# Laying the softmax shift of a head into its score operand: masked product on VectorE or two row transfers

## The edit

Before, VectorE splits the turned values, lays them out over 64 partitions times ten tiles and multiplies by a mask that leaves each tile's row in place. Now it copies the turned values once, and two transfers from the SyncE queue write ten partitions each into one partition of Q2. The split into high and low part is made by GpSimd ahead of the turn. The last links of GpSimd's chain stand one step later, VectorE's drain one step earlier, the residual additions at other steps, and ScalarE's small exponentials behind its row exponentials. In the SyncE queue the last transfer of a shift stands ahead of the loads of the first experts, which before were issued once the scores of the sixth head were done.

```diff
--- before.py
+++ after.py
@@ -141,7 +141,7 @@
         row_sum = place("row_sum", [P, T], F32, r_w + 24192)
         row_log = place("row_log", [P, T], F32, r_w + 24256)
         row_exp = place("row_exp", [P, T], F32, r_w + 24320)
-        tile_mask = place("tile_mask", [P, T], F32, r_w + 24384)
+        row_shift = place("row_shift", [P, T], F32, r_w + 24384)
 
         bias_raw = place("bias_raw", [2 * NE, 2 * D], F32, r_w + 24512)
         res_stage = place("res_stage", [P, 2, D], F32, r_w + 28608)
@@ -520,14 +520,25 @@
                         sp.wait_ge(s_resadd, t)
                         sp.dma_start(res_dram[cols(v), :], res_stage[0:rows(v), v % 2, :]).then_inc(s_resout[v % 2], 16)
 
+            def place_shift(h):
+
+                wait_drained(sp, ("turn", h))
+                for part, p0 in ((0, DH), (1, 96)):
+                    sp.dma_start(stack(h)[DH + part:DH + part + 1, Q2, :].bitcast(F32), row_parts[p0:p0 + T, :]).then_inc(s_shift, 16)
+
             for h in range(1, NH):
                 if h >= 3:
                     wait_filled(sp, last_scores(h - 3))
                 load_stack(h)
                 if h == 2:
+                    place_shift(0)
                     load_biases()
+                    place_shift(1)
                 if h in (3, 4):
                     residuals(5 * (h - 3), 5 * (h - 2))
+                if h >= 3:
+                    place_shift(h - 1)
+            place_shift(NH - 1)
 
             def load_expert(e):
                 sp.dma_start(experts[:, e * EXPERT:(e + 1) * EXPERT], w_experts[e]).then_inc(s_raw[e], 16)
@@ -658,12 +669,11 @@
                     ins.then_inc(s_lse, 1)
                     return
                 chain(ins)
-                pool.wait_ge(s_shift, h)
-                for c in (DH, 96):
-                    last = pool.tensor_tensor(neg_shift[:, c:c + T], row_neg[:, :], row_log[:, :], ALU.subtract)
-                    if c == DH:
-                        chain(last)
-                last.then_inc(s_neg, 1)
+                chain(pool.tensor_tensor(row_shift[:, :], row_neg[:, :], row_log[:, :], ALU.subtract))
+                pool.wait_ge(s_shift, 32 * h)
+                chain(pool.tensor_copy(neg_shift[:, DH:DH + T].bitcast(F32R), row_shift[:, :]))
+                pool.tensor_tensor(neg_shift[:, 96:96 + T].bitcast(F32R), row_shift[:, :], neg_shift[:, DH:DH + T], ALU.subtract) \
+                    .then_inc(s_neg, 1)
                 pool.wait_ge(s_neg, h + 1)
 
             links = [0]
@@ -720,8 +730,8 @@
                     context_hi(i, 2 * h)
                 if j == 6 and h:
                     context_hi(i, 2 * h - 1)
-                if h + 1 < NH and 12 <= j <= 15:
-                    row_sums(i, h + 1, j - 11)
+                if h + 1 < NH and 13 <= j <= 16:
+                    row_sums(i, h + 1, j - 12)
                 if j == 1 and 1 <= h <= NH - 3:
                     wait_filled(pool, last_scores(h - 1))
                     pool.wait_ge(s_phi, i + 1)
@@ -730,8 +740,8 @@
                     clear_biases(i)
                 if 8 <= i < 24 and i % 2 == 0:
                     split_biases((i - 8) // 2)
-                if h in (1, 2) and j in (5, 8, 11, 15, 17):
-                    add_residual(5 * (h - 1) + (5, 8, 11, 15, 17).index(j))
+                if h in (1, 2) and j in (2, 4, 7, 9, 11):
+                    add_residual(5 * (h - 1) + (2, 4, 7, 9, 11).index(j))
                 if h == 3 and 6 <= j < 10:
                     split_output_weights(j - 6)
                 if h == 3 and 15 <= j < 19:
@@ -1009,7 +1019,7 @@
                 h, c, t = halves(i)
                 st = stack(h)
                 if i % (2 * T) == 0:
-                    pe.wait_ge(s_shift, h + 1)
+                    pe.wait_ge(s_shift, 32 * (h + 1))
                 if i == 0:
                     wait_drained(pe, ("v", T - 2))
                 o_ = begin(("ST", i))
@@ -1333,11 +1343,11 @@
                 act.activation(pr[0:r, i % DEEP, 0:w], o_[0:r, at0:at1], ACT.Exp).then_inc(drained["S"], 1)
                 if i >= 13 and j in (3, 13):
                     context_low((i - 13) // T)
-                if 12 <= j <= 15 and h + 1 < NH:
-                    sums_exp(h + 1, j - 12)
                 if i:
                     for piece in rows_at(i - 1):
                         row_exps(*piece)
+                if 12 <= j <= 15 and h + 1 < NH:
+                    sums_exp(h + 1, j - 12)
                 if i >= STEPS - T:
                     if i == STEPS - T:
                         act.wait_ge(s_x1, 16 * T)
@@ -1733,7 +1743,6 @@
             step(dve.memset(piece_neg[:, :, :, :], 0.0))
             step(dve.memset(piece_sum[:, :, :, :], 1.0))
             step(dve.memset(neg_shift[:, :], 0.0))
-            step(dve.tensor_tensor(tile_mask[:, :], ident[:, DH:DH + T], ident[:, 96:96 + T], ALU.add))
 
 
             def row_maximum(h, a, c):
@@ -1768,30 +1777,22 @@
                     ins.then_inc(s_lse, 1)
                     return
                 step(ins)
+                step(dve.tensor_tensor(row_shift[:, :], row_neg[:, :], row_log[:, :], ALU.subtract))
+                step(dve.tensor_copy(neg_shift[:, DH:DH + T].bitcast(F32R), row_shift[:, :]))
+                dve.tensor_tensor(neg_shift[:, 96:96 + T].bitcast(F32R), row_shift[:, :], neg_shift[:, DH:DH + T], ALU.subtract) \
+                   .then_inc(s_neg, 1)
+
+            def shift_rows(h):
+
+                o_ = wait_filled(dve, ("turn", h))
                 if h:
-                    dve.wait_ge(s_shift, h)
-                step(dve.tensor_tensor(neg_shift[:, DH:DH + T], row_neg[:, :], row_log[:, :], ALU.subtract))
-                dve.tensor_tensor(neg_shift[:, 96:96 + T], row_neg[:, :], row_log[:, :], ALU.subtract).then_inc(s_neg, 1)
-
-            def rows_to_stack(h, key):
-
-                o_ = wait_filled(dve, key)
-                parts = row_parts[DH:P, :]
-                step(dve.tensor_copy(parts.bitcast(F32R), o_[DH:P, 0:P]))
-                dve.tensor_tensor(row_parts[96:P, :], o_[96:P, 0:P], row_parts[96:P, :], ALU.subtract) \
-                   .then_inc(drained[jobs[key][0]], 1)
-                wait_drained(dve, key)
-                return dve.tensor_tensor(stack(h)[DH:P, Q2, :].rearrange("p (t q) -> p t q", t=T),
-                                         parts.unsqueeze(1).to_broadcast([DH, T, P]),
-                                         tile_mask[DH:P, :].unsqueeze(2).to_broadcast([DH, T, P]), ALU.mult)
-
-            def shift(h):
-                rows_to_stack(h, ("turn", h)).then_inc(s_shift, 1)
+                    dve.wait_ge(s_shift, 32 * h)
+                dve.tensor_copy(row_parts[DH:P, :], o_[DH:P, 0:P]).then_inc(drained[jobs[("turn", h)][0]], 1)
 
             for t in range(T):
                 r = rows(t)
                 if t == T - 1:
-                    shift(0)
+                    shift_rows(0)
                 o_ = wait_filled(dve, ("v", t))
                 dve.tensor_tensor(val_f[0:r, t, :, DH:2 * DH], o_[0:r, 0:D].rearrange("p (h d) -> p h d", h=NH),
                                   row_c[0:r, 0, :].rearrange("p (h d) -> p h d", h=NH), ALU.add) \
@@ -1829,14 +1830,14 @@
                     row_maximum(*piece)
                 if i >= LAG - 1:
                     prob_lo(i - LAG + 1)
+                if j == 17 and h + 1 < NH:
+                    shift_rows(h + 1)
                 if j == 11 and h + 1 < NH:
                     row_sums(h + 1, 0)
                 if j in (15, 17):
                     context(2 * h, j - 15)
                 if j in (5, 7) and h:
                     context(2 * h - 1, j - 5)
-                if j == 18 and h + 1 < NH:
-                    shift(h + 1)
             for i in range(STEPS - LAG + 1, STEPS):
                 prob_lo(i)
```

## What the kernel has to compute

```python
q = (x @ Wq + bq).reshape(B, S, NH, dh)
k = (x @ Wk + bk).reshape(B, S, NH, dh)
v = (x @ Wv + bv).reshape(B, S, NH, dh)
scores = jnp.einsum('bqhd,bkhd->bhqk', q, k) / sqrt(dh)
attn = jax.nn.softmax(scores, axis=-1)
ctx = jnp.einsum('bhqk,bkhd->bqhd', attn, v).reshape(B, S, D)
```

## Baseline

| | |
|---|---|
| median of 3 runs | 1086.6 us (1084.5 to 1087.27) |
| profiled execution | 1084.16 us, span 1082.1 us, mean granted clock 0.95 |
| busy over the span | PE 88%, DVE 68%, ACT 37%, POOL 35% |
| 705 to 750 us, one head | PE 38.21, DVE 40.06, ACT 29.73, POOL 33.58 us busy of 45, granted clock 0.96 |

### Profiler output for the unedited kernel

How to read it: one execution, slowest core, us unless ns; L and a number is a source line. 1 busy time by engine, 2 the same in 40 slices (tenths; PEclk the granted TensorE clock), 3 DMA queues, 4 the chain that set the end, 5 groups by cost and what they waited for, 6 DMA issues and landing times.

```text
span 1082.1 us, 14864 instructions
## 1 busy us (share of the span) xinstructions
PE 947.5 (88%) x5037; PEld 741.0 (68%) x5037; DVE 738.8 (68%) x1315; ACT 401.3 (37%) x733; POOL 373.6 (35%) x425
## 2 busy tenths in 40 slices
PE   2979999999999999899789788887989889975993
PEld 1835565566888876588678677776878768774771
DVE  7466877876127557523578798988889866763687
ACT  2201011111122210412557576666667646224450
POOL 4420000000400042003105796869567465105562
PEclk9989999999999999899999999999999999956997
DMA  7210000000110001458800334130230221623450
GB/s 238 78 39 1 1 1 0 1 1 1 40 39 1 1 4 75 144 160 263 224 1 2 77 92 118 63 96 18 68 82 11 84 73 41 253 76 117 137 157 16
DMA packets 25507, 78.29 MB, mean 72 GB/s; under 512 B 5323, under 2 KB 5331, under 8 KB 23140
## 3 DMA queue, kind: packets, MB, share of 16 engines
q1 hardware_dynamic: 20164, 63.58, 18.9%
q0 software_dynamic: 4080, 11.48, 3.5%
q10 hardware_dynamic: 1200, 2.40, 1.0%
HBM read 54.31 MB, written 22.62 MB: 71 GB/s over the span
## 4 chain that ended last, share of the span: by engine, by line
PE 68%; DVE 18%; ACT 6%; issue 3%; POOL 3%; DMA 0%; DVEq 0%; SPq 0%; ACTq 0%; POOLq 0%
PE psum L824 12%; PE psum L894 10%; PE psum L835 8%; PE psum L953 6%; PE psum L910 4%; PE psum L999 3%; DVE pr_l L1811 3%; PE psum L1020 3%; DVE piece_neg L1742 3%; PE psum L1021 3%; PE psum L1000 2%; PE psum L1042 2%; PE psum L1167 2%; PE psum L1038 2%; ACT psum L1238 2%
## 5 line engine op out<-in xcount | busy, mean ns | idle before, releaser
L689 POOL CAST pr_h<-pr 128x626 fp32r<-128x626 f32 (+3 forms) x160 | 143.0, 899 | 145.9 <-ACT pr L1333 143.0
L1742 DVE TENSOR_REDUCE piece_neg<-psum 128x1 f32<-128x626 f32 (+3 forms) x160 | 127.7, 804 | 43.4 <-PE psum L1000 42.6
L1811 DVE TENSOR_TENSOR pr_l<-pr,pr_h 128x626 fp32r<-128x626 f32 (+3 forms) x160 | 148.2, 931 | 12.8 <-POOL pr_h L689 12.3
L1333 ACT ACTIVATE pr<-psum 128x626 f32<-128x626 f32 (+3 forms) x160 | 110.8, 693 | 104.2 <-PE psum L1021 103.5
L700 POOL CAST w_h<-stage 128x2048 fp32r<-128x2048 f32 x8 | 15.2, 1906 | 332.0 <-PE psum L824 228.2
L1577 DVE TENSOR_SCALAR hot_src<-iota,edge_t 125x1280 bf16<-125x1280 f16 x177 | 100.8, 570 | 36.3 <-PE psum L894 19.1
L1238 ACT ACTIVATE psum<-psum,piece_neg 128x626 f32<-128x626 f32 (+3 forms) x160 | 119.9, 749 | 7.4 <-DVE piece_neg L1742 6.6
L894 PE MATMUL psum<-hot_src,hot_dst 125*128 125x512 bf16 x531 | 111.8, 353 | 8.6 <-DVE hot_dst L1579 8.6
L894 PEld LDWEIGHTS psum<-hot_src,hot_dst 125*128 125x128 bf16 x531 | 40.2, 99 | 76.7 <-DVE hot_dst L1579 51.2
L1042 PE MATMUL psum<-pr_l,val 128*64 128x314 f32 (+3 forms) x320 | 74.9, 316 | 9.8 <-DVE pr_l L1811 9.6
L999 PE MATMUL psum<-big 128*128 128x314 f32 (+1 forms) x200 | 65.1, 335 | 18.3 <-ACT psum L1238 12.2
(11 more groups left out here) (354 smaller groups left out, 2261.4 us busy)
## 6 DMA issues: line engine op xcount, KB each, us to landing
stage<-in_w_all SPq DMA_DIRECT2D x10, 1024.0 KB, 4.8
qk_dram<-big SPq DMA_DIRECT2D x32, 320.0 KB, 4.4
experts<-in_w_experts SPq DMA_DIRECT2D x8, 1024.0 KB, 8.7
big<-qk_dram SPq DMA_DIRECT2D x20, 320.0 KB, 8.5
stack_x<-qk_dram SPq DMA_DIRECT2D x12, 320.0 KB, 7.7
big<-qk_dram SPq DMA_DIRECT2D x5, 640.0 KB, 5.1
acc<-in_x SPq DMA_DIRECT2D x9, 256.0 KB, 4.3
x_dram<-acc SPq DMA_DIRECT2D x9, 256.0 KB
```

The lines of the kernel that those rows point to most:

```text
L689: pool.tensor_copy(pr_h[0:r, i % DEEP, 0:w], pr[0:r, i % DEEP, 0:w]).then_inc(s_phi, 1)
L1333: act.activation(pr[0:r, i % DEEP, 0:w], o_[0:r, at0:at1], ACT.Exp).then_inc(drained["S"], 1)
L1742: dve.tensor_reduce(piece_neg[0:rows(a), h % 2, a, c:c + 1], o_[0:rows(a), at0:at1], AX.X, ALU.max, negate=True) \
L1811: dve.tensor_tensor(pr_l[0:r, i % DEEP, 0:w], pr[0:r, i % DEEP, 0:w], pr_h[0:r, i % DEEP, 0:w].bitcast(F32), ALU.subtract).then_inc(s_plo, 1)
```

## Expected

It took TensorE to pace the attention heads' steps, VectorE close behind, both queuing behind the shift at head ends. 12 us of waits saved - 6 for later turns + 3 of other gains gave 9 us less: 1077 us, range 1068 to 1087.

## On the chip

New time over old: 1.0286, so slower.

The change made the kernel slower: 1117.83 us median of four runs (1115.41 to 1118.9) beside 1086.93 us, a ratio of 1.0286 with a 95% interval of 1.0261 to 1.031. The profiled execution has a span of 1116.9 us.

The account below looks back on a forecast made before the run.

Parts of the forecast that it names:

- what goes at a head's end: At head ends, the waits for VectorE's drain and the masked product go: 8.5 + 3.2 + 0.7, about 12 us.
- the transfers would be hidden: Two transfers filling the rows, landing in 2.4 us, fit between turn and next head's scores, where over 5 us remain.
- GpSimd's move costs 0.85 us at each turn, 6 us in all: GpSimd's last link a step later, behind a context copy, plus one 0.21 us operation: turn 0.85 us later, seven times.
- other gains would return 3 us: Relieved VectorE, row exponentials no longer behind small ones, fewer idle stretches ahead of lower-clock stretches: about 3 us back.
- The way to a slower kernel that it named: Turn waits over 2 us for GpSimd, transfers land late, 1 us per head net loss: 1093 us; slower chance 0.08.

## Review

### Why the prediction was wrong

It forecast 1077 us and the kernel took 1117.83. The main cause of the loss is one placement. GpSimd and ScalarE work out a head's shift in turn: GpSimd does a few small operations (a link of its chain), and ScalarE takes a small exponential of the result. The four links moved from steps 12 to 15 of a head's 20 to steps 13 to 16, while the small exponentials stayed at 12 to 15. With the links alone moved back the changed kernel took 1079.2 us, 38.6 us less; with the links alone moved later the kernel before took 1126.59 us, 40.0 us more.

**That what goes at a head's end is worth about 12 us: right in size.** The trace before had 12.4 us of TensorE's waits for VectorE's drain and for the masked product. They are gone after, and step 19 of a head fell from 4.16 to 2.28 us. With the transfers and all else of the change but the chain's step and ScalarE's order the kernel took 1075.0 us, 11.6 us under before. That this is so near to 12 is in part luck: in its trace the last three steps of the seven heads save 16.6 us together, and the moved residual additions lose 5.7.

**That the transfers would be hidden: right.** In the same kernel, with GpSimd's chain and ScalarE's order as before, two transfers of 5 KB are issued at 709.56 us and the scores that read them start at 714.15 with no wait. In the changed kernel they come still earlier against their use, at 722.00 and 730.63. The first expert loads were issued at 919 us instead of 844, and no matmul waits for them or for the new transfers.

**That GpSimd's move costs 0.85 us at each turn, 6 us in all: this is the step that failed.** It counted the chain as work that merely ends later, at one place, the turn. Even there it was too small. TensorE stood 16.2 us ahead of the seven turns, all ended by GpSimd, beside 7.0 before: 9.2 us more, 1.3 a head. About 0.5 us of that is the one operation more, which the prediction took at 0.21 us and which lasted 0.74 to 0.75 us in five of the seven heads. And it put nothing for the clock behind the longer idle time: at the boundary read, 9.2 us with a granted clock of 0.50 (1.2 GHz) followed the turn where the kernel before had 3.0 us at this level, and over the heads the lower level took about 75 us instead of 16.5. TensorE's busy time for the same matmuls rose by 18.8 us. How much of this is due to the turn's idle time and how much to the shorter ones of the loop is not shown. The Trainium skill (TensorE: Matmul & The Clock Gate, What's actually happening) puts it that the engine is throttled by default and that activity releases it; the trace agrees, with 0.98 as the mean of the 11 us that end in the idle time, 0.50 behind it, and 0.99 in the 9.4 us after that, in which TensorE was busy without a gap.

**What the prediction did not see was the second place, the loop.** Before, GpSimd's link at step j waited for ScalarE's small exponential of step j, and ScalarE's small exponential at step j waited for the link of step j - 1. One engine of the pair was always a step behind, so there was slack. In the changed kernel the link of step j feeds the small exponential of step j, and the link itself stands in GpSimd's order behind the split that needs the large exponential of step j. ScalarE then can't begin the large exponential of step j + 1. Its waits for the logarithms rose from 12.2 to 35.6 us, TensorE's for the large exponential from 4.9 to 23.0, and steps 13 and 15 from 1.71 and 2.36 to 3.32 and 3.48 us. With the small exponentials moved a step later as well, the loop opens and the kernel takes 1102.68 us, 15.2 less, although the turn then waits longer (29.9 us). With the links alone later in the kernel before, the turn waits only 1.9 us more than there, and the steps 13 to 16 of seven heads last 41 us longer, which is the whole loss of 40.0 us. The Trainium skill (Perfetto Trace Analysis, Tensor Engine Instruction) states that ScalarE, VectorE and GpSimd are "strict FIFO"; the trace agrees, as in both steps read the large exponential, which stood behind the waiting small one, started only 0.11 us after it (710.49 and 710.60, 713.16 and 713.27).

**That other gains would return 3 us: not found.** With the chain at its old steps, row exponentials ahead of the small ones took 1079.2 us and the old order 1075.0, intervals that overlap (0.9892 to 0.9952 and 0.9866 to 0.9936), so no gain is shown. VectorE's 14.7 us less of work is contained in the 11.6 us.

**The way to a slower kernel that it named was half right.** It had the turn waiting over 2 us for GpSimd, which happened (2.3 us a head), and gave this 1093 us; it also asked for late transfers, which did not happen, and priced neither the clock behind the turn nor the stall of ScalarE.

**A smaller cost was overlooked.** The residual additions moved to earlier steps and in heads 1 and 2 GpSimd stands 7.4 us for their loads, which wait among the next operand loads; step 6 of these heads lasts 3.0 and 4.2 us instead of 1.8. No run moved the additions alone.

Open: how the 38.6 us divide between loop and turn. Opening the loop alone gave 15.2 us, with a turn that was later still; if a later turn costs no less, the loop's part is at least 15.2 us and the turn's, with the clock behind it, at most 23.5. The starts of the large exponentials point the same way: between the changed kernel and the one with the links moved back, the steps 12 to 16 of seven heads differ by 17.6 us and the steps 17 to 19 by 24.2.

### What to carry to other kernels

When two engines with ordered queues hand a small chain back and forth beside the main pipeline, write down for each hand-over in which step it is made and in which it is used, on both sides. A move of one side by a step can turn a hand-over across steps into one within a step, and then everything that stands behind it in both queues is added to the step. Price it by the loop it closes, not by the microsecond it moves. Moving both sides opens the loop again but puts off the end of the chain: with both a step later the kernel took 1102.68 us, with neither 1079.2. An idle TensorE stretch can cost twice, as it did here: read the granted clock behind it.

### What the runs showed of the hardware that was not expected

GpSimd's tiny operations vary by a factor of up to 5 without a wait in the profile. In the kernel before the subtraction that ends the chain, on 128x10, took 0.21 us in the median of 14 and 1.02 us at most. In the changed kernel its counterpart (L672) took 0.75 us at 719.75, while VectorE ran this one:

```profile
719.64 0.80 DVE L1812 TENSOR_TENSOR pr_l<-pr,pr_h 128x624 fp32r<-128x624 f32 x1
```

Its neighbours at 718.84 and 720.84 took 0.21 and 0.20. In the kernel before, three links in a row took 0.77, 0.66 and 0.25 us (at 698.68, 699.53 and 700.27), the first under a VectorE subtraction of the same kind from 698.59 to 699.39, the second under a VectorE addition of two tiles in SBUF from 699.30 to 700.12, and the third under nothing but VectorE's maximum, which reads PSUM. The longest one came next:

```profile
700.61 1.02 POOL L663 TENSOR_TENSOR neg_shift<-row_neg,row_log 128x10 f32<-128x10 f32 x1
...
700.76 0.79 DVE L1811 TENSOR_TENSOR pr_l<-pr,pr_h 128x624 fp32r<-128x624 f32 x1
```

This holds throughout: of the small 128x10 operations that timelines of the kernel before list one by one between 565 and 960 us, 27 took over 0.4 us, and each of them overlapped such a two-input VectorE operation. The other 57 took 0.28 us or less; one of them overlapped one, for 0.06 us, while 26 overlapped the maximum. The Trainium skill (GPSIMD Engine Reference, Specifications) lists GpSimd's SBUF interfaces as shared with VectorE, with contention with VectorE instructions in a two-port performance mode or with two SBUF inputs; these rows agree, but no run took the VectorE operation away. A chain of such links at their short durations, as the prediction counted it, is therefore sized too low.
